# Cross-attention and gated self-attention: a setup by batches with raw x turned, and value tiles in groups of 2, 3, 3

**Trace summary.** How to read it: one execution, slowest core, us unless ns; L and a number is a source line. 1 busy time by engine, 2 the same in 40 slices (tenths; PEclk the granted TensorE clock), 3 DMA queues, 4 the chain that set the end, 5 groups by cost and what they waited for, 6 DMA issues and landing times.

```text
span 511.9 us, 6413 instructions
## 1 busy us (share of the span) xinstructions
PE 481.3 (94%) x2299; PEld 292.1 (57%) x2299; DVE 361.3 (71%) x632; ACT 232.3 (45%) x325; POOL 284.8 (56%) x159
## 2 busy tenths in 40 slices
PE   2899599988999999999999999999999999999997
PEld 2687467755554556555555655554555555554587
DVE  3947778667778787877767777778687877765632
ACT  2243874332545535454535454544535454536310
POOL 2601212257395949576776768495949576674000
PEclk9997699999999999999999999999999999999999
DMA  8100013540512111111121111111011011430323
GB/s 271 30 1 1 2 41 123 160 155 1 186 42 47 27 43 42 34 43 37 27 52 23 42 21 54 24 42 48 27 41 42 22 43 42 91 119 1 104 81 108
DMA packets 24005, 29.95 MB, mean 59 GB/s; under 512 B 10467, under 2 KB 17158, under 8 KB 23558
## 3 DMA queue, kind: packets, MB, share of 16 engines
q1 hardware_dynamic: 22822, 25.35, 17.8%
q0 software_dynamic: 1152, 4.19, 2.2%
HBM read 16.49 MB, written 8.65 MB: 49 GB/s over the span
## 4 chain that ended last, share of the span: by engine, by line
PE 66%; DVE 23%; ACT 6%; issue 2%; DMA 1%; SPq 1%; DVEq 0%
PE psO L1172 18%; PE psM L1056 12%; PE psS L1142 9%; PE psS L1154 8%; DVE row_max L768 5%; DVE k L759 4%; DVE kk L758 4%; DVE qq L755 4%; ACT prob L624 3%; PE psO L1188 3%; PE psS L1199 2%; PE psS L1095 2%; PE psM L1199 2%; PE psM L1008 2%; ACT qq L578 1%
## 5 line engine op out<-in xcount | busy, mean ns | idle before, releaser
L461 POOL TENSOR_TENSOR acc<-acc,prob 128x1024 f32<-128x1024 f32 x90 | 214.1, 2379 | 56.4 <-ACT prob L624 49.9
L768 DVE TENSOR_REDUCE row_max<-psM 128x1 f32<-128x512 f32 x256 | 169.7, 689 | 69.3 <-PE psM L1056 65.0
L624 ACT ACTIVATE prob<-psS 128x1024 f32<-128x1024 f32 x128 | 130.8, 1023 | 142.9 <-PE psS L1154 142.9
L1172 PE MATMUL psO<-prob,v_raw 128*64 128x512 f32 x512 | 123.8, 605 | 0.0
L1056 PE MATMUL psM<-kk,qq 128*128 128x512 f32 x256 | 100.6, 426 | 3.7 <-DVE row_max L768 0.7
L1142 PE MATMUL psS<-qq,kk 128*128 128x512 f32 x256 | 82.2, 402 | 0.7 <-ACT xnT L608 0.7
L1154 PE MATMUL psS<-qm,k 66*128 66x512 f32 x256 | 80.8, 396 | 0.0
L1056 PEld LDWEIGHTS psM<-kk,qq 128*128 128x128 f32 x256 | 44.5, 187 | 60.0 <-issue 43.1
L1172 PEld LDWEIGHTS psO<-prob,v_raw 128*64 128x64 f32 x512 | 31.0, 136 | 57.0 <-issue 50.0
L461 POOL TENSOR_TENSOR acc<-prob 128x1024 f32<-128x1024 f32 x15 | 35.4, 2358 | 46.3 <-ACT prob L624 46.3
L1142 PEld LDWEIGHTS psS<-qq,kk 128*128 128x128 f32 x256 | 46.7, 189 | 24.9 <-issue 12.2
(11 more groups left out here) (189 smaller groups left out, 558.4 us busy)
## 6 DMA issues: line engine op xcount, KB each, us to landing
qm<-qq SPq DMA_DIRECT2D x16, 256.0 KB, 3.0
v_d<-xnT POOLq DMA_DIRECT2D x8, 512.0 KB, 3.5
v_raw<-v_d SPq DMA_DIRECT2D x16, 256.0 KB, 2.9
wide<-weight_d SPq DMA_DIRECT2D x32, 128.0 KB, 2.9
x_sb<-in_x_dram SPq DMA_DIRECT2D x4, 512.0 KB, 7.2
base_d<-x_sb SPq DMA_DIRECT2D x1, 2048.0 KB, 7.8
wo_raw<-in_L_ffn_Wo_dram SPq DMA_DIRECT2D x2, 512.0 KB, 6.0
base<-base_d SPq DMA_DIRECT2D x1, 1024.0 KB, 8.5
```

What stands on the lines that cost most here:

```text
L461: nc.gpsimd.tensor_tensor(acc[:, u % 2, :], *ins, ALU.add).then_inc(sum_done, 1)
L624: act.activation(prob[:, s % NPB, :], psS[:, s % 2, :], ACT.Exp, scale=SCALE).then_inc(exp_done, 1)
L768: dve.reduce_max(row_max[:, m // NH, m % NH:m % NH + 1], unit_half(psM, m % NH), AX.X).then_inc(max_found, 1)
L1172: mm = pe.matmul(unit_half(psO, u % 2)[half * DH:(half + 1) * DH, :], v_raw[u % NS][:, t, :], unit_half(prob[:, (NT * u + t) % NPB, :], ha ...
```

**Starting point.**

| | before |
|---|---|
| time, median of 2 | 514.19 us (510.6 to 517.79) |
| profiled execution: time / span | 513.62 us / 511.9 us |
| TensorE matmul busy | 481.3 us (94%) |
| VectorE busy | 361.3 us (71%) |
| ScalarE busy | 232.3 us (45%) |
| GpSimd busy | 284.8 us (56%) |
| granted clock, mean | 0.983 |

**Computes.**

```python
def xattn(x1, ctx):              # x1 (2, 1024, 256), ctx (2, 64, 256)
    q = x1 @ Wq1.T + bq; k = ctx @ Wk1.T + bk; v = ctx @ Wv1.T + bv
    return softmax(q @ k.T) @ v
def ffn(x):                      # 8 heads of 64
    s = sigmoid(x @ Ws)          # the 3 largest of 8 gates are kept, the others are 0
    q = x @ Wq; k, v = x @ Wkv
    out = softmax(q * 64**-0.5 @ k.T) @ v            # per head, 1024 x 1024 scores
    proj = out @ Wo + bo                             # per head
    return sum over heads of proj * scores           # scores: the kept gates
x = x + xattn(layernorm(x), ctx)
return x + ffn(layernorm(x))
```

**Change tried.** The host hands ctx, Wk and Wv over already transposed, and the two biases of q and k as columns; they are fetched from ScalarE's queue. x is turned as it lands, without its norm. The mean is taken out of Wq's rows (`row_mean`), and the scores of the cross-attention are multiplied by 1/std and given their bias on VectorE. The second norm, its transpose and the splits run batch by batch, with the first unit's projection, the logits and the value tiles of batch 0 ahead of batch 1's norm. GpSimd adds the cross output of 12 tiles instead of 8 and does two steps of the gates' ranking. In the loop the value tiles stand in groups of 2, 3 and 3 where they stood in four groups of 2, and the maxima have other places.

```diff
+            def turn_x(k):
+                pe.wait_ge(x_in[k // 2], 16)
...
-            for b in range(B):
-                half = slice(b * NT, (b + 1) * NT)
-                dve.wait_ge(sc1_done, b + 1)
...
+            def shifted_scores1(b):
...
+                dve.tensor_tensor(scores1, scores1, rstd[:, half].unsqueeze(2).broadcast_to([P, NT, KEYS]), ALU.mult).then_inc(scaled1, 1)
+                dve.wait_ge(scaled1, b + 1)
+                dve.tensor_tensor(scores1, scores1, fold_b[:, b * KEYS:(b + 1) * KEYS].unsqueeze(1).broadcast_to([P, NT, KEYS]),
+                                  ALU.add).then_inc(biased1, 1)
+                dve.wait_ge(biased1, b + 1)
+                dve.reduce_max(mx1[:, half], scores1, AX.X).then_inc(max1_done, 1)
...
+            turn_x(0)
+            turn_x(1)
+            (k of the context from wkT, ctxT)
+            turn_x(2)
+            turn_x(3)
+            (fold with Wq, values of the context)
+            scores1(0)
+            for k in range(4, G // 2):
+                turn_x(k)
+            scores1(1)
+            turn_prob(0)
+            out1(0)
+            turn_prob(1)
+            out1(1)
+            for k in range(4):
+                turn_xn(k)
...
+            for half in range(NH):
+                pe.wait_ge(xT_lo_kept, 2 * (half + 1))
+                project(0, half, psM)
+            for c in range(2):
+                pe.wait_ge(cross_kept, 10 + 2 * c)
+                logit_chunk(c)
+            for g in range(4):
+                value_tile(g)
+            for k in range(4, 8):
+                turn_xn(k)
+                value_tile(k)
+                first_maxima()
+            for c in range(2, 4):
+                logit_chunk(c)
+            value_tile(8)
+            first_maxima()
...
+            value_tile(9)
+            first_maxima()
+            project(1, 0, psO)
+            value_tile(10)
+            first_maxima()
+            project(1, 1, psO)
+            value_tile(11)
+            first_maxima()
+            value_tile(12)
+            value_tile(13)
+            turn_max(0)
+            value_tile(14)
+            pe.wait_ge(gate_step, 7)
+            (three turns of the gates)
+            value_tile(15)
...
-            GAPS = ((0, 0, 1), (0, 1, 2), (2, 0, 1), (0, 1, 1), (2, 0, 1), (0, 1, 1), (2, 0, 0), (0, 0, 0))
+            GAPS = ((0, 0, 1), (0, 1, 2), (2, 0, 1), (2, 0, 1), (0, 1, 1), (2, 0, 1), (1, 0, 0), (0, 0, 0))
+            VALUES = {1: (-2, -1), 4: (0, 1, 2), 7: (3, 4, 5)}
...
-                    if t % 2:
-                        if t == 1 and u:
-                            pv_tile(u - 1, NT - 2)
-                            pv_tile(u - 1, NT - 1)
-                            denominators(u - 1)
-                        if t > 1:
-                            pv_tile(u, t - 3)
-                            pv_tile(u, t - 2)
+                    for v in VALUES.get(t, ()):
+                        if v >= 0:
+                            pv_tile(u, v)
+                        elif u:
+                            pv_tile(u - 1, NT + v)
+                    if t == 1 and u:
+                        denominators(u - 1)
```

More of the change, by code:

```diff
@@ L296, in _, with fetch_x @@
         def _(sp):
-            for i in range(4):
+            def fetch_x(i):
                 w = G // 4
                 sp.dma_start(x_sb[:, i * w:(i + 1) * w, :], x_tiles[:, i * w:(i + 1) * w, :]).then_inc(x_in[i], 16)
[L300 to L312, removed]
             def fetch_wqk(h):
@@ L361, in set_max @@
                              neg_max[:, :].bitcast(F32)).then_inc(max_set, 16)
+            fetch_x(0)
+            fetch_x(1)
             fetch_wqk(0)
+            sp.dma_start(ws_raw[:, :, :], ws2.rearrange("(cc p) h -> p cc h", p=P)).then_inc(small_landed, 16)
+            fetch_x(2)
+            fetch_x(3)
+            sp.dma_start(wv_raw[:, :, :], wkv_heads[:, :, HD:2 * HD]).then_inc(wv_landed, 16)
+            sp.wait_ge(bo_cleared, 1)
+            for row in (0, 32, 64, 96):
+                sp.dma_start(bo_raw[row:row + H, :], bo2).then_inc(small_landed, 16)
             fetch_wqk(1)
@@ L366, in _ @@
             copy_q(1)
-            sp.wait_ge(gate_row, 1)
-            sp.dma_start(gate_d.rearrange("k r i -> r k i"), g_unitT[:, :, :]).then_inc(gate_stored, 16)
+            for i in range(STAGES):
+                sp.wait_ge(v_stored[i], 16)
+            fetch_v(0)
+            set_max(0)
             sp.wait_ge(gate_stored, 16)
@@ L375, in _ @@
                              gate_d[1 + row // 32 % 2].rearrange("(h g) i -> h (g i)", h=H)).then_inc(gates_back, 16)
-            set_max(0)
             for i in range(STAGES):
                 sp.wait_ge(v_stored[i], 16 * (G // 2 // STAGES))
-            for v in range(2):
-                fetch_v(v)
+            fetch_v(1)
             for u in range(U):
@@ L489, in _ @@
             nc.gpsimd.memset(gate_st[:, :].bitcast(F32), 0.0).then_inc(bo_split, 1)
-            for t in range(NT):
-                pool.wait_ge(cross_kept, t + 1)
-                nc.gpsimd.tensor_tensor(x_sb[:, NT + t, :], x_sb[:, NT + t, :], xn[:, NT + t, :], ALU.add).then_inc(x1b_done, 1)
+            for g in range(NT // 2, G):
+                pool.wait_ge(cross_kept, g - NT // 2 + 1)
+                nc.gpsimd.tensor_tensor(x_sb[:, g, :], x_sb[:, g, :], xn[:, g, :], ALU.add).then_inc(x1b_done, 1)
+            for r in range(G // 4):
+                store_v(r)
+            ahead = xn[:, 0:4, :].rearrange("p g c -> p (g c)").rearrange("p (g h k) -> p g h k", h=H, k=H)
+            tied = xn[:, 4:8, :].rearrange("p g c -> p (g c)").rearrange("p (g h k) -> p g h k", h=H, k=H)
+            pool.wait_ge(rank_step, 2)
+            nc.gpsimd.tensor_tensor(tied, tied, before[:, :, :].unsqueeze(1).broadcast_to([P, G, H, H]), ALU.mult).then_inc(rank_step, 1)
+            pool.wait_ge(rank_step, 3)
+            nc.gpsimd.tensor_tensor(ahead, ahead, tied, ALU.add).then_inc(rank_step, 1)
+            for r in range(G // 4, G // 2):
+                store_v(r)
             split_wqk(1)
-            for r in range(G // 2):
-                store_v(r)
             pool.wait_ge(v_done, G)
@@ L543, in norm_half @@
[L543 to L548, removed]
             def keep_xnT(k):
-                act.wait_ge(xn_turned, k + 1)
+                act.wait_ge(x_turned, k + 1)
                 act.copy(xnT[:, :, 2 * k * P:(2 * k + 2) * P].rearrange("p c (g q) -> p g c q", q=P),
@@ L559, in keep_xT_hi, with exp1 @@
                          turned_bank(k).rearrange("p (g c q) -> p g c q", g=2, c=CC)).then_inc(xT_hi_kept, 1)
[L561 to L568, removed]
+            def exp1(b):
                 act.wait_ge(sub1_done, b + 1)
@@ L579, in keep_hi, with keep_logits, keep_v @@
                 act.copy(kk[s][DH:P, view], src[DH:P, view]).then_inc(k_hi_kept, 1)
[L582 to L598, removed]
+                if z < 2:
+                    act.wait_ge(k_hi_kept, NH * z + half + 1)
+                    act.copy(kk[s][0:DH, view], kk[s][DH:P, view]).then_inc(kk_kept, 1)
+            def keep_logits(c):
                 act.wait_ge(logits_done, c + 1)
[L600 to L603, removed]
+                act.copy(logits[:, c * HALF:(c + 1) * HALF], psO[0:2 * H, (c % 2) * HALF:(c % 2 + 1) * HALF]).then_inc(logits_kept, 1)
+            def keep_v(g):
                 act.wait_ge(v_done, g + 1)
@@ L608, in _ @@
                 act.copy(v_stage[:, r % STAGES, :, g % 2, :], bank(g % 4).rearrange("p (h d) -> p h d", d=DH)).then_inc(v_kept, 1)
[L609 to L613, removed]
+            keep_xnT(0)
+            keep_xnT(1)
+            act.wait_ge(kT_done, 1)
+            for dd in range(CC):
+                act.activation(kT1[:, dd, :], psO[:, dd * P:(dd + 1) * P], ACT.Identity,
+                               bias=bk_col[:, dd:dd + 1]).then_inc(kT_kept, 1)
@@ new lines, in _ @@
+            keep_xnT(2)
+            keep_xnT(3)
+            act.wait_ge(fold_done, 1)
+            act.copy(foldT[:, :, :], psM[:, 0:C]).then_inc(fold_kept, 1)
+            act.copy(fold_b[:, :], psM[:, HALF:HALF + P]).then_inc(fold_kept, 1)
+            std(0)
+            for k in range(4, G // 2):
+                keep_xnT(k)
+            act.wait_ge(v1_cleared, 1)
+            act.wait_ge(v1_done, 1)
+            for b in range(B):
+                for odd in range(2):
+                    act.copy(v1[odd * KEYS:(odd + 1) * KEYS, b, odd, :],
+                             psO[b * KEYS:(b + 1) * KEYS, HALF:HALF + C]).then_inc(v1_spread, 1)
@@ new lines, in _ @@
+            std(1)
+            exp1(0)
+            keep_probT(0)
+            exp1(1)
+            for g in range(NT // 2, NT):
+                keep_cross(g)
+            keep_probT(1)
+            for g in range(NT, G):
+                keep_cross(g)
+            std(2)
+            for g in range(4):
+                norm(g)
+            keep_xT_hi(0)
+            for g in range(4, ACT_NORMS):
```

(255 more changed lines are left out.)

263 lines of the change are left out of this document (107 added, 156 removed).

**Effect.** New time over old: 1.024, so slower.

| | before | after |
|---|---|---|
| time, median | 512.68 us (509.45 to 518.23) | 523.34 us (522.05 to 525.19) |
| ratio to before, 95% interval | | 1.024 (1.0213 to 1.0266) |
| profiled execution: time / span | 513.62 / 511.9 us | 526.91 / 525.2 us |
| TensorE matmul busy | 481.3 us | 478.7 us |
| VectorE busy | 361.3 us | 363.2 us |

The change makes the kernel 2.4% slower. The forecast was 504 us. All engines do about the same work as before, so time was lost in waits and in clock. The profiled execution is longer than every other of the kernel after and has the lowest mean granted clock (0.974 against 0.98 to 0.984), so its first unit may be longer than in most of them.

A forecast was written before the change was run, and what follows sets the result against it. The prediction took TensorE, busy 99% of the loop, as the bound. It summed 513.6 - 8.5 (setup) + 1 (gate matrix) - 2 (loop) to about 504 us, range 494 to 513.

The forecast's parts named there:

- the loop start near 96 us: Setup: first score matmul of the 16-unit loop comes 8 to 9 us earlier than 104.57 us.
- forecast 33: Setup: cross-attention output near 33 us instead of 41.04, with turning of ctx, Wk and Wv off TensorE.
- forecast 52: Setup: first projection near 52 us, 12 to 13 earlier, as the second norm needs only batch 0 before it.
- the sum of about 24 us from 8 us on: Setup: TensorE turns x, makes the fold and does both batches' scores, some 24 us from about 8.
- the wait for the gate matrix: Before the loop: only one value tile left behind the gate matrix, so 1 to 2 us may come back.
- two transfers of about 3 us: Gate matrix before the loop: two transfers of about 3 us each still to go with one value tile left.
- 3 us won by one group fewer: Loop: one value group fewer in 15 units saves about 3 us.
- 2 us gained: Loop: net gain after the saving from fewer groups, stalls at three maxima and shorter waits at a unit's start.
- The switching cost: Loop: two maxima behind a value group take 0.66 us against 0.47 elsewhere, about 0.19 us per change into or out.
- a shorter wait at the unit's start: Loop: other waits on VectorE at a unit's start shorten, as the group before is longer; no separate size.
- The stall at three maxima: Loop, third tile: three maxima in a row with two banks, 0.69 us to clear one; up to 0.5 us a unit.
- The strongest way to slower: Loop and setup: maxima stall every unit 0.5 us and in-order ScalarE and VectorE waits erase setup's lead; 518 us, no separate chance.

**Why the prediction was wrong.**

The prediction was 504 us (494 to 513), the measured time 523.34 us, 2.4% above before.

**Main cause.** The new order of value tiles and maxima in the loop made each of 14 units 1.32 us longer, 25.28 against 23.96. With only that order put back, the kernel took 504.24 us with a unit of 23.92 in the middle of the loop; the order costs 19.1 us. The larger part of it is one VectorE operation on 128x8 elements, the negation of the row maxima. In the new order it begins 0.7 us into a GpSimd addition of 2.4 us and ends with it: 1.75 us, against 0.57 before, where it met only the last half microsecond of an addition. The next unit's maxima can't be turned until it is done, and TensorE waits 0.8 us a unit there. With GpSimd's addition held back until the operation was over, and nothing else changed, it took 0.17 us, the unit fell to 24.33 and the kernel to 510.94 us, 12.4 us less. Changing the operation's form instead left it at 1.75 us and the kernel at 524.28. What is left, 24.33 against 23.96 a unit, goes with three maxima in a row at one place, which the kernel before does not have.

**Setup: right in direction, undersized by half.** The prediction let the loop start near 96 us, 8 to 9 us earlier; it started at 87.22, 17.35 us earlier. It was already ahead at the cross output (27.13 us, forecast 33), and the first projection began at 45.06 us (forecast 52). The step that failed was the sum of about 24 us from 8 us on for turning x, fold and scores: TensorE began at 8.96 us and had done both batches' scores at 25.9, some 17 us. With the loop's old order the new setup made the kernel 1.4% faster than before (0.6 to 2.2%).

**Gate matrix: the mechanism was seen, its size was wrong.** The prediction gave 1 to 2 us to the wait for the gate matrix, which goes through memory before the first unit's bias products can use it. The matrix left for memory at 86.4 us, and TensorE could use it at 94.57: 8.2 us, of which it waited 5.02. The prediction had counted two transfers of about 3 us, and it did not count the clock: behind the wait TensorE ran for 18.9 us at a mean granted clock of 0.54. The stretch from the first score to the turn of the maxima became 32.83 us against 22.49; in five other kernels with the same wait it took 27.4 to 30.4. With the bias products moved two tiles later the wait and the low clock were gone, the stretch took 18.1 us (two of the eight products had left it, and the second unit was 1.4 us longer), and the kernel 513.27 us, 10.1 us less.

**Loop: the sign was wrong.** The prediction counted 3 us won by one group fewer, less some stalls, 2 us gained. The switching cost that it read is there: two maxima behind a group take 0.66 us in the kernel after too. So are the gains: of the 0.8 us that three maxima in a row cost (an estimate from start times in the trace), only 0.37 a unit was left once the short operation was no longer held, so some 0.4 a unit, 6 us in all, was won by one group fewer and by a shorter wait at the unit's start. Two terms failed. The stall at three maxima was put at up to 0.5 us a unit and counted at less; TensorE's wait there is 0.4 us (5.6 over 14 units), but from the first of the three to what follows it takes 1.59 us, 0.8 more than the same maxima apart. And the sum had no term for GpSimd: when its addition no longer held VectorE's short operation, the unit fell from 25.27 us to 24.33, by 0.94. In the trace GpSimd's additions wait for exponentials and these for scores, so a new order of TensorE's work moves the additions against that operation. That it took 0.57 us and ended with an addition was visible in the trace of before (GpSimd, then VectorE; the second addition ends at 150.68 us):

```profile
145.78 4.90 POOL L461 TENSOR_TENSOR acc<-acc,prob 128x1024 f32<-128x1024 f32 x2 [0.21 <-ACT prob L624]
150.14 0.57 DVE L778 TENSOR_SCALAR max_parts<-top_max 128x8 fp32r<-128x8 f32 x1
```

**The strongest way to slower** was named as 518 us by stalls at the three maxima and a lost setup lead. The stalls came, larger than named; of the setup lead of 17.35 us 7 were left behind the first unit, and the held operation was not in it.

**What stays open.** With old places of the maxima but the groups of 2, 3, 3 the unit was 25.01 us and the kernel took 518.22; with new places and four groups of two it was 25.57 at best and the kernel took 571.8. In both, three maxima stand in a row twice a unit. That the two parts depend on each other is shown; that the threes are what is left of the loss is read from the traces of all four orders, and no run changed them alone. Why the clock stayed low for most of 18.9 us in the profile and came back sooner in others with the same wait is not known. A kernel with the late bias products and the held-back addition together was not run.

**What to carry to other kernels.**

Before moving work on the busiest engine, look in the trace for short VectorE operations whose duration varies, and see whether they end with a GpSimd instruction: their cost depends on the phase of the two engines, and a new order changes it (0.57, 1.08 and 1.75 us for the same operation in three orders, 0.17 undisturbed). If such an operation lies on the path, let the long GpSimd instruction wait for it. When small pieces of work with two buffers are spread between larger ones, count after every change where three of them meet. A result that makes a trip through memory needs a place in the order with all of that trip behind it, since here an idle stretch of 5 us was followed by 18.9 us at nearly half the clock.

**What the runs showed of the hardware.**

- Two forms of a 128x8 operation on VectorE, with one and with two SBUF inputs, both took 1.75 us inside a GpSimd addition, and 0.17 us without one. A reduction of 128x16 elements took 0.17 us inside the same addition.
- The operation right behind the held one took 0.17 us although GpSimd had more additions to do: it started 0.08 us ahead of the next one.
- Where both engines started within 0.01 us of each other, the product took 2.39 us in one unit and 0.17 in another of the same run; it was held in ten units of fourteen.
- TensorE was busy for 17.42 of 18.9 us and still had a granted clock of 0.54 on average, behind a stretch in which it was busy for 2.38 of 7.4 us. From 130 us to the end of that run the clock was 1.00.
